# A two-layer graph network: gathers that read their indices in place, straight-line sums, and a reordered last program

**Trace summary.** One profiled execution on the slowest core, in us unless ns is written; L12 is line 12 of the kernel. 1 busy time (PEld: TensorE's weight loads), 2 busy tenths in 40 slices (PEclk: granted clock), 3 DMA queues, 4 the chain that ended last, 5 costly groups with the idle time before them and its releaser, 6 DMA issues. The chain is left out here.

```text
span 6152.0 us, 102772 instructions
## 1 busy us (share of the span) xinstructions
PE 4578.2 (74%) x26822; PEld 3641.5 (59%) x26823; DVE 3281.2 (53%) x7421; ACT 2718.4 (44%) x7490; POOL 3579.4 (58%) x3847
## 2 busy tenths in 40 slices
PE   5746666664499975888888887353469999999999
PEld 3434444443244444878887786242258888888888
DVE  7658888865666675222222222625735555555554
ACT  6623111110388842323232322252347777777776
POOL 3357777773377754777777776152255555555551
PEclk9967888876699998888888887555579999999999
DMA  3269999987266633222222224155943333333332
GB/s 115 78 201 309 302 300 303 311 281 172 84 192 194 192 111 117 59 59 56 59 56 59 56 58 49 43 155 158 275 110 111 111 111 111 114 108 111 106 110 41
DMA packets 540968, 853.11 MB, mean 139 GB/s; under 512 B 107316, under 2 KB 404422, under 8 KB 540537
## 3 DMA queue, kind: packets, MB, share of 16 engines
q0 software_dynamic: 155200, 394.25, 24.7%
q1 hardware_dynamic: 378264, 428.97, 22.0%
q10 hardware_dynamic: 7200, 26.22, 1.4%
HBM read 623.02 MB, written 232.53 MB: 139 GB/s over the span
## 5 line engine op out<-in xcount | busy, mean ns | idle before, releaser
L732 POOL DMA_INDIRECT es_got<-TAB,es_idx x1088 | 1064.5, 978 | 370.3 <-issue 314.3
L2712 POOL DMA_INDIRECT sx_got<-XN,sx_idx x833 | 804.3, 966 | 384.6 <-issue 362.3
L846 POOL DMA_INDIRECT es_got<-KV,es_idx x832 | 813.3, 978 | 273.7 <-issue 241.2
L2875 ACT ACTIVATE sx_hT<-sx_HP,se_bias,se_scale 128x128 f32<-128x128 f32 x1568 | 627.3, 453 | 435.9 <-PE sx_HP L2968 407.0
L927 PE MATMUL es_QP<-Q,es_OLT 128*128 x1664 | 559.4, 494 | 173.9 <-ACT es_OLT L886 173.9
L2766 DVE TENSOR_TENSOR sx_AGG<-sx_AGG,sx_SUMS 128x256 f32 x833 | 350.6, 421 | 499.0 <-issue 90.9
L1091 DVE COPY feats<-es_got 128x64 f32 (+1 forms) x272 | 54.3, 200 | 1047.0 <-DMA es_got<-TAB,es_idx 964.9
L1273 PE MATMUL ev_SP<-ev_W,ev_OL 128*128 128x264 f32 x1664 | 528.3, 438 | 56.3 <-DVE AGG L1256 23.7
L927 PEld LDWEIGHTS es_QP<-Q,es_OLT 128*128 128x128 f32 x1664 | 387.5, 244 | 296.8 <-issue 232.2
L1122 PE MATMUL es_HP<-es_xT,fe_w 128*128 128x128 f32 x3200 | 506.7, 324 | 19.7 <-DMA es_xT<-XT 19.7
L886 ACT ACTIVATE es_OLT<-es_OT 128x512 f32<-128x512 f32 x209 | 124.8, 597 | 850.5 <-PE es_OT L913 850.5
(11 more groups left out here) (432 smaller groups left out, 9146.2 us busy)
## 6 DMA issues: line engine op xcount, KB each, us to landing
VE<-es_got SPq DMA_DIRECT2D x208, 512.0 KB, 5.3
ev_got<-VE SPq DMA_DIRECT2D x208, 512.0 KB
HOT<-es_OL SPq DMA_DIRECT2D x272, 128.0 KB, 2.0
ev_OL<-HOT SPq DMA_DIRECT2D x68, 512.0 KB, 3.8
YE<-es_y SPq DMA_DIRECT2D x200, 128.0 KB
cb_y<-YE ACTq DMA_DIRECT2D x50, 512.0 KB, 5.3
es_got<-TAB,es_idx POOLq DMA_INDIRECT x1088, 2.4
sx_got<-XN,sx_idx POOLq DMA_INDIRECT x833, 3.1
```

What stands on the lines that cost most here:

```text
L732: nc.gpsimd.indirect_dma_start(got[:, slot, k, :], None, table, bass.IndirectOffsetOnAxis(ap=idx[:, slot, k:k + 1].bitcast(u32), axis=0)). ...
L846: nc.gpsimd.indirect_dma_start(got[:, slot, k, :], None, table, bass.IndirectOffsetOnAxis(ap=idx[:, slot, k:k + 1].bitcast(u32), axis=0)). ...
L2712: nc.gpsimd.indirect_dma_start(got[:, j, :], None, table, bass.IndirectOffsetOnAxis(ap=idx[:, parity, j:j + 1].bitcast(u32), axis=0)).then ...
L2875: last = s_.activation(hT[l][:, slot, j, :], HP[l][:, j * P:(j + 1) * P], ACT.Relu, bias=se.bias[l][:, e, j:j + 1], scale=se.scale[l][:, e ...
```

**Old kernel.**

| | us |
|---|---|
| median of three runs (6167.7 to 6210.46) | 6169.17 |
| profiled execution | 6153.78 |
| its span | 6152.0 |
| TensorE busy (share of the span) | 4578.2 (74%) |
| GpSimd busy | 3579.4 (58%) |
| VectorE busy | 3281.2 (53%) |
| ScalarE busy | 2718.4 (44%) |

**Reference program.**

```python
edge_index = jnp.stack([src, dst])          # 100,000 edges over 6,250 nodes of 256 values
x = x + _L0_gnn_ref(_layernorm(x), src, dst, ...)      # attention over the edges: q[dst] . k[src], softmax per dst
x = x + _L0_ffn_ref(_layernorm(x)[None], ...)[0]       # graph attention (131,072 edges) gates four experts, two chosen
x = x + _L1_gnn_ref(_layernorm(x), edge_index, ...)    # z = (1+eps)*h + segment_sum(h[src], dst)
#   z = relu(z @ W1 + b1) @ W2 + b2; relu(layernorm(z + h))
x = x + _L1_ffn_ref(_layernorm(x)[None], ...)[0]       # eight experts of three layers, all weighed by a softmax router
```

**Change tried.**

1. In three programs the gathers take their row numbers straight from the array `src`; ScalarE's copies into `idx` and the waits for them are gone. The loops around those gathers are written out.
2. The loops of the attention sums and the graph's sums are written out on all engines.
3. The weights of the last program get their place in memory before the gates, and the gates' program issues their loads.
4. In the last program's prologue the isomorphism layer and the first norm stand between the groups of the second and third tile's sums instead of behind them, and the scales of the experts' layers come after group 4 of the third tile.
5. In each tile VectorE adds groups 0 and 1 before it waits for the exponential; before, it was group 0 alone.

```diff
-def gather_rows(nc, pool, table, got, idx, indexed, aside, gathered, steps, one_more=False):
...
+def gather_rows(nc, pool, table, got, src, gathered, step):
+
+    slot = step % SLOTS
+    for k in range(UNIT):
+        at = step * UNIT + k
+        nc.gpsimd.indirect_dma_start(
+            got[:, slot, k, :], None, table,
+            bass.IndirectOffsetOnAxis(ap=src[:, at:at + 1].bitcast(u32), axis=0)).then_inc(gathered[slot], 16)
...
-            gather_rows(nc, pool, table, got, idx, indexed, pool_aside, gathered, steps)
+            for s in range(steps):
+                if s >= SLOTS:
+                    pool.wait_ge(scored, s - SLOTS + 3)
+                gather_rows(nc, pool, table, got, arr["src"], gathered, s)
...
-            with pe.Fori(0, steps // SLOTS) as t:
+            for t in range(steps // SLOTS):
...
-def gates(nc, AGG, ROW, GATE, b_gat, gamma, beta, consts):
+def gates(nc, AGG, ROW, GATE, b_gat, gamma, beta, ahead, fetched, consts):
...
+            with nc.allow_non_contiguous_dma("short vectors"):
+                for to, part in ahead:
+                    sp.dma_start(to, part).then_inc(fetched, 16)
...
             sums(0)
             dve.wait_ge(fetched, 16 * len(items))
             iso.one_plus_eps(c.link)
-            se.scales(dve, c.link, bn_asked, bn_raised)
-            sums(1)
             iso.front_ask(dve, norms["front"], 0, 16)
             front(0, 0, 1)
+            iso.front_ask(dve, norms["front"], 1, 16)
+            sums(1)
             iso.back_ask(dve, norms["back"], c.link, 1)
-            iso.back(dve, norms["back"], c.link, 0, x[:, 0, :], 2)
-            sums(2)
-            iso.front_ask(dve, norms["front"], 1, 16)
-            front(1, 1, 3)
+            iso.back(dve, norms["back"], c.link, 0, x[:, 0, :], 3)
+            front(1, 1, 2)
+            norms["norm"].ask(x[:, 0, :])
+            sums(2, 0, 3)
+            norms["norm"].get(x[:, 0, :], xn[:, 0, :], 4)
+            dve.sem_inc(normed, 1)
+            sums(2, 3, 5)
+            se.scales(dve, c.link, bn_asked, bn_raised)
+            sums(2, 5, 7)
             iso.front_ask(dve, norms["front"], 0, 32)
-            norms["norm"].ask(x[:, 0, :])
-            norms["norm"].get(x[:, 0, :], xn[:, 0, :], 5)
-            dve.sem_inc(normed, 1)
+            sums(2, 7)
             iso.back_ask(dve, norms["back"], c.link, 2)
-            front(2, 0, 4)
+            front(2, 0, 5)
...
                 if before_last(s, LEAD):
-                    adds(s + LEAD, 1 - half, 0, tag)
+                    for v in range(2):
+                        adds(s + LEAD, 1 - half, v, tag)
                 dve.wait_ge(exped, s + 1)
...
                 for e in range(count):
-                    if before_last(s, LEAD):
+                    if e and before_last(s, LEAD):
                         adds(s + LEAD, 1 - half, e + 1, tag)
```

More of the change, by code:

```diff
@@ L796, in attention_scores @@
         second = EdgeSort(nc, ctx, "s2", CHUNKS2, edges[0], edges[1], sorted_to, consts, [bank], bank[:, 0:512], flip)
-        indexed, hot, turned, turned_sb, queried, scored, multiplied, pool_aside = (
-            sem(n) for n in ("indexed", "hot", "turned", "turned_sb", "queried", "scored", "multiplied",
-                             "pool_aside"))
+        hot, turned, turned_sb, queried, scored, multiplied = (
+            sem(n) for n in ("hot", "turned", "turned_sb", "queried", "scored", "multiplied"))
         stored = [sem(f"stored{i}") for i in range(SLOTS)]
@@ L839, in _ @@
         def _(pool):
[L840 to L848, removed]
-            second.clear(pool)
[L851 to L856, removed]
+            second.clear(pool)
+            for s in range(steps):
+                if s == windows_at(marks["sorted"][0]):
+                    second.windows(pool)
+                if s >= SLOTS:
+                    pool.wait_ge(stored[s % SLOTS], s // SLOTS * 16 + 16)
+                    pool.wait_ge(scored, s - SLOTS + 3)
+                gather_rows(nc, pool, table, got, arr["src"], gathered, s)
         @block.sync
@@ L893, in _ @@
             for s in range(steps):
-                act.wait_ge(scored, s + 1)
-                indices((s + 2) % SLOTS, slice((s + 2) * UNIT, (s + 3) * UNIT))
                 act.wait_ge(queried, s + 1)
@@ L980, in graph_scores_and_experts @@
         YP = [ctx.enter_context(nc.psum_tensor(f"es2_YP{i}", [P, 512], f32)) for i in range(2)]
-        indexed, hot, turned, turned_sb, queried, scored, copied, pool_aside, act_aside = (
-            sem(n) for n in ("indexed", "hot", "turned", "turned_sb", "queried", "scored", "copied", "pool_aside", "act_aside"))
+        hot, turned, turned_sb, queried, scored, copied = (
+            sem(n) for n in ("hot", "turned", "turned_sb", "queried", "scored", "copied"))
         hid, hid_sb, summed, taken, held = (sem(n) for n in ("hid", "hid_sb", "summed", "taken", "held"))
@@ L1038, in _ @@
         def _(act):
-            def indices(slot, at):
-                nc.scalar.activation(idx[:, slot, :], arr["src"][:, at], ACT.Copy).then_inc(indexed, 1)
             def turn_copy(half):
@@ L1066, in _ @@
             act.sem_inc(hid_sb, 2)
-            indices(0, slice(0, UNIT))
-            indices(1, slice(UNIT, 2 * UNIT))
             act.wait_ge(turned, 1)
@@ L1199, in _ @@
         def _(sp):
-            with sp.Fori(0, steps // SLOTS) as t:
+            for t in range(steps // SLOTS):
                 for slot in range(SLOTS):
@@ L1212, in _ @@
             nc.gpsimd.memset(AGG[:], 0.0).then_inc(cleared, 1)
-            with pool.Fori(0, steps // SLOTS) as t:
+            for t in range(steps // SLOTS):
                 for slot in range(SLOTS):
@@ L1224, in _ @@
         def _(act):
-            with act.Fori(0, steps // SLOTS) as t:
+            for t in range(steps // SLOTS):
                 for slot in range(SLOTS):
@@ L1245, in _ @@
             dve.sem_inc(added, CR)
-            with dve.Fori(0, steps // SLOTS) as t:
+            for t in range(steps // SLOTS):
                 for slot in range(SLOTS):
                     half = slot % 2
-                    tiles = load_tiles(dve, f"ev1_dve{slot}", arr, bass.ds(t * SLOTS * UNIT + slot * UNIT, UNIT))
+                    tiles = load_tiles(dve, f"ev1_dve{t}_{slot}", arr, bass.ds(t * SLOTS * UNIT + slot * UNIT, UNIT))
                     for k in range(UNIT):
@@ L1316, in _ @@
         def _(sp):
-            with sp.Fori(0, steps // DEEP) as t:
+            for t in range(steps // DEEP):
                 for s in range(DEEP):
@@ L1336, in _ @@
             dve.sem_inc(summed, DEEP)
-            with dve.Fori(0, steps // DEEP) as t:
+            for t in range(steps // DEEP):
                 for s in range(DEEP):
@@ L1384, in _ @@
             fill(0, 0)
-            with act.Fori(0, steps // DEEP - 1) as t:
+            for t in range(steps // DEEP - 1):
                 group(t, DEEP + 1)
@@ L1390, in _ @@
         def _(pool):
-            with pool.Fori(0, steps // DEEP) as t:
+            for t in range(steps // DEEP):
                 for s in range(DEEP):
@@ L1406, in _ @@
             pe.wait_ge(placed, 3)
-            with pe.Fori(0, steps // DEEP) as t:
+            for t in range(steps // DEEP):
                 for s in range(DEEP):
-                    regs = [pe.alloc_register(f"ev2_place{s}_{k}") for k in range(STEP)]
+                    regs = [pe.alloc_register(f"ev2_place{t}_{s}_{k}") for k in range(STEP)]
                     pe.load(regs, place[0:1, bass.ds(t * (DEEP * STEP) + s * STEP, STEP)])
@@ L2362, in sb @@
         def sb(n, s, d=f32):
-            return ctx.enter_context(nc.sbuf_tensor(f"gi_{n}", s, d))
+            return ctx.enter_context(nc.sbuf_tensor(f"gi_{n}", s, d, side="right"))
         self.nc, self.X, self.AGG, self.ident = nc, X, None, consts["ident"]
@@ L2482, in sb @@
         def sb(n, s, d=f32):
-            return ctx.enter_context(nc.sbuf_tensor(f"se_{n}", s, d))
+            return ctx.enter_context(nc.sbuf_tensor(f"se_{n}", s, d, side="right"))
         w = [sb(f"w{i}", [P, count, 2, D]) for i in range(3)]
@@ L2581, in root_number, with neighbours_and_experts @@
     return 6 + sum(len(root_kinds(i)) for i in range(s)) + at
-def neighbours_and_experts(nc, table, X_out, edges, iso, se, consts):
+def neighbours_and_experts(nc, table, X_out, edges, iso, se, items, fetched, consts):
     count, layers, last_slot = se.count, 2, TILES - 1
@@ L2625, in neighbours_and_experts @@
         SUMS = [ps(f"SUMS{i}", [P, 2, D]) for i in range(2)]
-        (arrived, fetched, indexed, apart, hot, collected, added, pool_aside, act_aside, bn_asked, bn_raised) = (
-            sem(n) for n in ("arrived", "fetched", "indexed", "apart", "hot", "collected", "added", "pool_aside", "act_aside",
-                             "bn_asked", "bn_raised"))
+        (arrived, apart, hot, collected, added, bn_asked, bn_raised) = (
```

(89 more changed lines are left out.)

10 lines of the change are left out of this document (removed).

**Estimate beforehand.** Gathers were taken to set the pace where index copies and loops go, TensorE to bound the last program. Terms 15 + 8 + 70 + 35 - 8 = 120 us took 6169 to 6049 us, range 5990 to 6115.

**After the run.** Run time went down by 3.1%.

| | before | after |
|---|---|---|
| median of four runs each, us | 6181.74 | 5998.38 |
| lowest to highest, us | 6167.7 to 6210.46 | 5959.76 to 6011.29 |
| ratio, with its 95% interval | | 0.9685 (0.9642 to 0.9727) |
| profiled execution, us | 6153.78 | 5995.82 |
| its span, us | 6152.0 | 5994.0 |

A forecast was written before the change was run, and what follows sets the result against it.

The forecast's parts named there:

- The last program's loop: Last program's tiles: group 1's adds ahead of the exponential's wait end before TensorE needs them; 70 us over 46 tiles.
- The shorter wait at the tile's edge: Last program, TensorE's wait on adds at each tile's edge: claimed to stay, so only 70 of 111.1 us counted.
- its strongest rival: Last program: 2.23 us idle follows VectorE, late gates hold TensorE; with spilled weights and fetch stalls 6180 us; no own chance.
- The attention sums and the graph's sums: Both sums' programs: without loops TensorE waits less on VectorE's adds; 15 us and 8 us counted.
- The gathers: Where index copies and loops go: gathers set the pace at about 1.25 us each; nothing counted.
- The prologue: Last program, ahead of the first tile: 124 us to the first expert layer becomes 89 us; 35 us go.
- The weights' spill into the combining: Weights loading in the idle gates may run some 8 us into the combining; counted as a loss of 8 us.

**Why the time fell by more than was forecast.**

The forecast was 120 us less, 6049 us, with a range down to 5990. The measured ratio of 0.9685 (0.9642 to 0.9727) is 195 us; on the median before of 6169.17 us that is 5975 us, below the range. The main cause of the outcome is the order of VectorE's work in the last program: with group 1's adds put ahead of the wait for the exponential and nothing else changed, the kernel took 6045.82 us beside 6160.09 us, ratio 0.9829 (0.9760 to 0.9898), and its last loop, from the first expert layer to the end, 1508.1 us instead of 1607.8. That is about 100 of the 195 us.

The steps that failed are two terms of the sum. The loop's was sized by TensorE's waits alone, 70 us, where 102 were measured; the gathers' was put at nothing, where the pair of traces shows 24. The attention sums add 10 us to the shortfall, a loss of 8 us that did not come adds 8, the rest 5. The ratios of the three parts that were run alone (reordering, loops written out, gathers) give 0.976 when multiplied; the prologue's 38.6 us, read from the pair of traces only, bring it to 0.969.

- **The last program's loop, 70 us forecast, 102 measured.** The mechanism held: TensorE stood until VectorE's adds of group 1, the second of the nine groups of sums in a tile, ended, and the adds came too late. The waiting itself was sized well: with the reordering alone TensorE's idle time fell by 74.9 us in the loop (101.2 to 26.3). The shorter wait at the tile's edge stayed, as forecast, at some 0.56 us a tile. What the sum left out is what a wait costs beyond its own length: without the long waits the same number of products took 24.9 us less busy time. Some 17 us of that is TensorE's clock. After the long wait the granted clock fell to 0.50 for a while in 10 of some 46 tiles, 34.1 us in all, which made those tiles about 34.75 us long instead of 33.07. The other 8 us are, by an estimate, products that no longer overlapped with the one ahead at a stop.

- **What made the adds late.** The forecast gave two reasons, the wait for the exponential (1.76 us) and 2.23 us of idle that it left unexplained, and its strongest rival was that this idle would follow VectorE and hold up TensorE as long as before. The runs name the idle: it is VectorE's load of two registers, slow when it begins shortly behind the issue of the store of a tile's output. With only that load moved ahead of the exponential, and the adds left behind it, the kernel took 6064.09 us beside 6160.09, ratio 0.9840. With only the store held back, VectorE's order untouched, it took 6099.72 us beside 6213.10, ratio 0.9846, and no load took over 0.55 us, where before the longest took 2.10. With the whole change the idle did follow VectorE: it stands ahead of group 2's adds now, 1.96 us long, but TensorE's next sums into the same buffer are not due so early. What holds the load behind the store's issue stays open.

- **The attention sums and the graph's sums, 15 and 8 us forecast, 25.4 and 9.7 measured.** Right in kind, and the first one sized too low: the forecast took only part of the 23.7 us in which TensorE waited on VectorE in the attention sums, and they fell to 2.5; gaps too short for the profile to name a releaser shrank too. With the loops alone written out the two programs took 551.3 and 227.6 us, down from 576.4 and 237.9, and the kernel's ratio was 0.9949 (0.9911 to 0.9986). The Trainium skill (Runtime: NRT & Kernel Launch, Instruction fetch mechanics) says that a taken branch can cost a fetch stall and names this as a reason to write loops out; the trace agrees in the direction, with TensorE's idle time in the attention sums at 30.7 us instead of 56.3. No run shows that a fetch was what the loops waited for.

- **The gathers, nothing forecast, 12.8 and 11.1 us shorter in the trace.** The forecast's reason, that gathers set the pace, held for the pace: 978 ns each and 0.30 us between them stayed. The error was to look only at the pace. The programs also stood for ScalarE's copies now and then, once for 15.90 us at the start of the graph's scores, where about 6 us of another wait are left. With the gathers of these two programs alone changed the ratio was 0.9976 (0.9935 to 1.0017), which by itself does not show the term; the times of that kernel and of the one before fall into two groups each, and within the groups it was 18 to 21 us shorter.

- **The prologue, 35 us forecast, 38.6 measured.** Right in the pair of traces: the chain stood 24.59 us for the weights before and no longer does, and the first expert layer comes 94.0 us after the combining ends, instead of 132.6. The earlier loads and the new order of the prologue were not run apart, so how the other 14 us divide is not shown.

- **The weights' spill into the combining, 8 us forecast, none measured.** Combining took 162.3 us before and 162.7 after; the loads fitted into the 41 us of the gates, whose packets end at about 4227 us, ahead of the combining at 4231.

- **The profiled pair shows 158 us, not 195,** because in the profiled execution after the unchanged program behind the attention sums had the lower clock for longer: 240.3 us at a mean clock of 0.57 instead of 197.0 us at 0.90.

**What to carry to other kernels.**

Price a wait of the bounding engine by what its clock does behind it as well as by its length; a look at the granted clock right after the wait tells. Where an engine idles with nothing named as its releaser, look at its queue's own instructions, register loads above all, and at which transfers were issued just before; compare slow and quick instances of the same tile. Where an engine loads addresses into registers behind a wait, try the load ahead of it; here that alone gave a ratio of 0.9840.

**What the runs showed of the hardware.**

- A register load of VectorE from on-chip memory took 0.31 us at the shortest and 0.52 us in the median, but up to 2.10 us when it began 0.51 to 2.20 us behind the issue of a 106 KB store to main memory; with the store moved the longest was 0.55 us. The hold began before the store's data moved and ended before they had all moved. The adds themselves took 0.42 us each either way. The Trainium skill (SBUF — State Buffer, SBUF: two separate sides) says that engine ports and the ports of the DMA are disjoint, and that a DMA and a compute operation don't slow each other. For the adds the trace agrees. Of register loads the Trainium skill (Runtime: NRT & Kernel Launch, Instruction fetch mechanics) says that they go over AXI, at about 200 ns a register; two registers would be 0.4 us by that figure, an estimate, and 0.52 us were measured here. Which path the load takes here, and what holds it, no run shows.

- The unchanged program behind the attention sums ran for different lengths of time at the lower of TensorE's two clock levels. Windows of that program, before, after, and with only the gathers changed (the second column is the length, the third TensorE's busy time; the last three are granted clock, DMA share and GB/s):

```profile
2220.26:2417.31 197.05, 121.15 (x652) 86.39 (x653) 146.84 (x604) 63.28 (x152) 92.58 (x250) 0.90 0.35 107
```

```profile
2180.97:2421.24 240.27, 184.77 (x650) 129.85 (x650) 146.03 (x603) 67.03 (x150) 92.23 (x250) 0.57 0.28 88
```

```profile
2204.74:2456.92 252.18, 202.41 (x650) 141.79 (x650) 146.47 (x603) 68.20 (x150) 92.40 (x250) 0.50 0.27 83
```

All seven profiled executions entered it at 0.50. In five of them the clock rose to 1.00 within 18 to 22 us of the first product, with the whole change after 182 us, and with the gathers alone changed not before the program's end. The same products took 121 us of busy time in the first of these three windows and 202 in the last, and the program 43 to 55 us more. With the loops alone written out it took 197.4 us, with the reordering alone 198.2. The nineteen timed runs of the kernel before fall into 6143.74 to 6160.09 us and 6191.47 to 6214.63 us, which fits such a difference; only the profiled runs show it. What decides when the clock rises stays open.
